# Folding a decoder layer's 64 rows onto both partition halves, from the output projection on

## The chip, the cores and the metric

The kernel runs on all eight cores of one Trainium2 chip. The eight cores share nothing: each computes 64 of the 512 query rows from inputs of its own. The metric is the device time in microseconds of the slowest core; lower is better.

## The reference

One post-norm decoder layer on `x` (2 batches, 256 rows, width 512) with a context of 512 rows per batch. Cut to what matters here:

```python
x = layernorm(x + attn(x))                    # causal, 32 heads of 16, ends in @ Wo.T + bo
x = layernorm(x + xattn(x, ctx))
x = layernorm(x + ffn(x))

def xattn(text, features):                    # one head of width 512
    fn = rmsnorm(features) * fn_w
    Q = rmsnorm(text @ Wq.T + bq) * qn_w
    K = rmsnorm(fn @ Wk.T + bk) * kn_w
    return softmax(Q @ K.T / sqrt(512)) @ fn

def ffn(x):                                   # H = 512, I = 256
    x = bfloat16(x)
    qg, sg = dynamic_quant(x, inv_gate)       # scale = max|x * inv| of a row / 127
    qu, su = dynamic_quant(x, inv_up)
    gate = (qg @ w_gate.T) * sg * s_wgate
    up = (qu @ w_up.T) * su * s_wup
    inter = bfloat16(clip(silu(gate) * up, -10, 10))
    qi, si = dynamic_quant(inter, inv_inter)
    return (qi @ w_down.T) * si * s_wdown
```

A layer norm, a softmax and a quantisation scale each need a sum or a maximum over a whole row.

## The kernel before

A core owns 64 query rows (`TQ`) of one batch. Everything is written out by hand: each engine has one program, in order, and engines wait for each other on semaphores (`done[...]`). There is no loop over data, so the order of the lines is the order of the work.

**Up to the context rows.** Self-attention keys, queries and values (L322 to L359), then eight groups of four heads: `scores`, `turn_probs`, `mix` on TensorE, maxima and head selection on VectorE, exponentials on ScalarE. Woven in are the 512 keys of the cross-attention: `turn_context` turns the context, and `cross_keys(f, part, parts)` (L280) forms a 128-wide block f of the keys as a sum of 12 products of 512 columns, with weights and context each split into a high and a low half (`fp32r`). `cross_keys(2)` and `cross_keys(3)` are left over to be TensorE's work beside the first layer norm.

**From the output projection on**, which is what the change touches, the 64 rows stand in this way:

- `project_out` (L303): 64 rows by 512 columns. The 64 rows stand twice, on partitions 0 to 63 and again on 64 to 127 (`attn` is [KC, 2, TQ], written by `twice`). So a product has weights of 128x128 and a moving operand of 256 columns, one for each of two column halves h, each into its bank. `x + bo` is added as four products with an identity (L311).
- the layer norm (VectorE L671, ScalarE L525): `bn_stats` on each column half, `bn_aggr`, then on ScalarE the root as Ln and Exp; VectorE normalises one half of the columns and ScalarE the other.
- x2 is turned (L394), and the cross-attention queries are formed transposed: 16 products with 128x128 weights and 64 moving columns (L403). `xq_w` and `xq_sq` are made of each of four blocks; `kappa` (a factor per key, L408) and `rho` (a factor per query, L420) are the two RMS norms.
- `cross_scores(h)` (L410): 4 products of 256 columns for each half h of the keys. The scores are scaled, their maximum is taken over 512 columns (L757, L759), ScalarE does the exponential (L603), the probabilities are turned (L428) and multiplied with the context (L435, 8 products of 256 columns).
- x3 is normalised, scaled for gate on partitions 0 to 63 and for up on 64 to 127 (the copies of the rows come in useful here), quantised (L776 to L786), turned (L447) and multiplied. The 8-bit weights times their scales are split into a high half (ScalarE, `gate_up_high`, `high("down")`) and a low half (GpSimd, `low`), so gate and up take 16 products of 256 columns (L454) with weights of 128x64.
- SiLU and the inner quantisation run on 64 partitions by 256 columns (L796 to L808); the down product is L475, with x3 added at L463; the last layer norm and the store follow.

`keep_busy` (L215) issues products of zeros in places where TensorE would wait: 16, 38, 8, 3 and 24 of them.

TensorE executes a product of fp32 operands as two passes, so 8 such products in the code are 16 records in the trace. An fp32r product is one record.

Of the kernel before, what the change touches and what calls it, by code (L numbers as in the profile page):

```python
# [15 lines left out]
F32 = mybir.dt.float32  # L16
# [31 lines left out]
START_BUSY, SOFTMAX_BUSY, QUANT_BUSY, INNER_BUSY = 17, 16, (38, 8, 3), 24  # L48

COLUMNS = 7  # L50
BQ, BK, XBK, XBQ, QNW, KNW, FNW = (KC * i for i in range(COLUMNS))


def decoder_core(nc, a, out):
    pe, act, dve, pool = nc.tensor, nc.scalar, nc.vector, nc.gpsimd

    with ExitStack() as ctx:
# [13 lines left out]
        w["gu"], w["down"], w_hl["gu"], w_hl["down"] = w["wk"], w["wv"], w_hl["wk"], w_hl["wv"]  # L71
        fn = sb("fn", [ST, D])
        rows = sb("rows", [4 * D + I])
        fnw_rows, inv_rows, s_gu_rows, s_down_rows = (rows[:, i * D:(i + 1) * D] for i in range(4))
        inter_rows = rows[0:TQ, 4 * D:4 * D + I]
        cols = sb("cols", [COLUMNS * KC])
        consts = sb("consts", [P + QH + 2 + HALF + QROWS])
        mask_b, ident, ident_b, ones_d = sb("mask_b", [P], BF16), sb("ident", [P]), sb("ident_b", [P], BF16), sb("ones_d", [P])
# [10 lines left out]
        own_sums, attn_raw, attn = sb("own_sums", [TQ, 2]), sb("attn_raw", [TQ]), sb("attn", [KC, 2, TQ])  # L89
# [8 lines left out]
        x2_rows, x3_sum = v[:, 0], v[:, 1]  # L98

        kappa, xs = w["wq"][:, 0], w["wq"][:, 1]  # L100
        sc_n = xs
        y, unscale = w["wq"][0:TQ, 2], w["wq"][0:TQ, 3, 0:TQ]
        later = probs[:].rearrange("p n k -> p (n k)")
        prob, x3 = later[:, 0:S], later[0:TQ, S:S + D]
        e_gate, sig = (later[0:TQ, S + D + i * I:S + D + (i + 1) * I] for i in range(2))
        qkw = sb("qkw", [KC])
        zeros = sb("zeros", [1], BF16)

        x_rows_hl, ident_r = sb("x_rows_hl", [2, D], F32R), sb("ident_r", [P], F32R)
        x_bo, x3b = sb("x_bo", [3, D]), sb("x3b", [D], BF16)  # L110
        x_rows, bo_rows, bv_rows = (x_bo[:, i] for i in range(3))
        x2_t = sb("x2_t", [KC, TQ])
        xq_w, xq_sq = sb("xq_w", [KC, 2, TQ]), k_t[:, 2:4].rearrange("p c l -> p (c l)").rearrange("p (k w t) -> p k w t", k=KC, w=2)
        prob_t = sb("prob_t", [ST, 2, TQ])
        quant, quant_t = sb("quant", [D], BF16), sb("quant_t", [KC, 2, TQ], F32R)
        gated = k_t[0:TQ, 0]
        inter, qi, qi_t = sb("inter", [I], BF16, TQ), sb("qi", [I], BF16, TQ), sb("qi_t", [IC, TQ], F32R)
# [844 lines left out]
```

## Time and profile before

| | |
|---|---|
| median of 2 runs | 93.73 us (93.60 to 93.86) |
| the profiled execution | 94.03 us |
| its span on the slowest core (core 3) | 91.6 us |
| spans of the other cores | 89.3 to 91.6 us |
| TensorE busy | 79.2 us, 86% of the span, 596 products |
| VectorE, ScalarE, GpSimd busy | 47.4, 44.5 and 37.7 us |
| HBM read | 11.54 MB, nearly all of it before 42 us |

The span runs from the first to the last instruction of a core; 2.4 us of the execution lie outside it. Everything below is read on core 3. A matmul's duration in the trace includes the way through the array, and matmuls overlap; so the time that a stream of them takes is read from the chain, where each piece ends where the next begins, and not from the busy time. PEld is TensorE's loading of weights, which runs beside the products. A row's bracket gives the idle time of its engine and what ended it.

### The profile page before, as it was taken

The numbers are of one execution on the slowest core, as the hardware profiler recorded it, in microseconds if no ns is written. First come the engines' busy times: TensorE is split into PE (matmuls) and PEld (weight loads), VectorE is DVE, ScalarE is ACT, GpSimd is POOL, SyncE is SP. The second block draws the span as 40 slices with busy tenths as digits, with TensorE's granted clock in tenths as the row PEclk, the third lists the DMA queues.
The fourth block names the chain that finished last, engine by engine and source line by source line (L and its number), as shares of the span: only waits on it lengthen the run. The fifth ranks groups of instructions, "written<-read, shape, count | busy, mean of one in ns | idle before, by whom it ended". The sixth has DMA issues, their size and how long they took to land.

```text
span 91.6 us, 1587 instructions; the slowest of 8 cores (89.3 to 91.6 us)
## 1 busy us (share of the span) xinstructions
PE 79.2 (86%) x596; PEld 63.2 (69%) x596; DVE 47.4 (52%) x121; ACT 44.5 (49%) x115; POOL 37.7 (41%) x42
## 2 busy tenths in 40 slices
PE   6977979998968499699999999999989999898800
PEld 4666969935845387587688878979868888785500
DVE  0044726589959985846330430340253669767440
ACT  5147412098999197754647293745241043451040
POOL 5300002029507962319909605599992000730000
PEclk9999999999999957999999999999999999999996
DMA  1999999999999999610000000000000000000002
GB/s 15 278 208 330 312 289 302 339 321 347 354 364 337 313 321 328 222 78 2 0 7 0 0 0 0 0 0 0 7 0 0 0 0 0 0 0 0 0 0 57
DMA packets 2774, 11.75 MB, mean 128 GB/s; under 512 B 400, under 2 KB 528, under 8 KB 1872
## 3 DMA queue, kind: packets, MB, share of 16 engines
q1 hardware_dynamic: 2768, 11.67, 39.9%
q8 instruction: 4, 0.07, 0.4%
q14 instruction: 2, 0.02, 0.0%
HBM read 11.54 MB, written 0.13 MB: 127 GB/s over the span
## 4 chain that ended last, share of the span: by engine, by line
PE 52%; DMA 15%; DVE 14%; ACT 10%; SPq 3%; issue 3%; DVEq 0%; ACTq 0%
DMA wv_sb<-wv 15%; PE bank L298 13%; PE bank L218 6%; PE bank L435 4%; DVE fn_sb L728 4%; PE bank L414 4%; PE bank L403 4%; PE bank L315 4%; SPq L186 3%; ACT junk_sb L552 3%; PE bank L242 3%; DVE wv_hl_sb L689 3%; PE bank L277 3%; ACT probs_sb L504 2%; PE bank L230 2%
## 5 line engine op out<-in xcount | busy, mean ns | idle before, releaser
L218 PE MATMUL bank<-zeros_sb 128*128 128x256 bf16 x106 | 14.6, 298 | 0.9 <-DVE zeros_sb L692 0.9
L298 PE MATMUL bank<-fn_hl_sb,xwk_hl_sb 128*128 128x512 f32 x48 | 13.1, 410 | 0.8 <-issue 0.8
L218 PEld LDWEIGHTS bank<-zeros_sb 128*128 128x128 bf16 x106 | 11.0, 107 | 3.3 <-DVE zeros_sb L692 0.9
L828 POOL TENSOR_TENSOR wv_hl_sb<-wv_sb,wv_hl_sb 128x512 fp32r<-128x512 f32 x4 | 5.7, 1441 | 13.9 <-ACT wv_hl_sb L494 13.9
L298 PEld LDWEIGHTS bank<-fn_hl_sb,xwk_hl_sb 128*128 128x128 f32 x48 | 8.6, 188 | 2.8 <-issue 1.1
L828 POOL TENSOR_TENSOR xwk_hl_sb<-xwk_sb,xwk_hl_sb 128x512 fp32r<-128x512 f32 x4 | 5.5, 1405 | 6.5 <-ACT xwk_hl_sb L494 6.5
L504 ACT ACTIVATE probs_sb<-bank,neg_max_sb 128x128 f32<-128x128 f32 (+1 forms) x16 | 6.6, 422 | 2.3 <-DVE neg_max_sb L639 2.3
L330 PE MATMUL bank<-x_hl_sb,wk_hl_sb 128*128 128x256 f32 x48 | 6.6, 295 | 1.1 <-ACT x_hl_sb L494 1.1
L330 PEld LDWEIGHTS bank<-x_hl_sb,wk_hl_sb 128*128 128x128 f32 x48 | 6.1, 190 | 1.9 <-ACT x_hl_sb L494 1.8
L357 PE MATMUL bank<-wv_hl_sb,x_hl_sb 128*128 128x512 f32 x24 | 6.8, 414 | 0.6 <-POOL wv_hl_sb L828 0.4
L494 ACT ACTIVATE wk_hl_sb<-first_sb 128x512 fp32r<-128x512 f32 x8 | 4.8, 629 | 4.8 <-DMA first_sb<-first 4.8
L873 POOL TENSOR_TENSOR xk_sq_sb<-xk_sq_sb 128x512 f32<-128x512 f32 x3 | 3.8, 1278 | 7.4 <-ACT xk_sq_sb L521 7.4
L861 POOL TENSOR_TENSOR first_sb<-first_sb,rows_sb 128x512 f32<-128x512 f32 x4 | 5.1, 1300 | 3.4 <-DMA first_sb<-w_gate_up 3.4
L357 PEld LDWEIGHTS bank<-wv_hl_sb,x_hl_sb 128*128 128x128 f32 x24 | 4.3, 188 | 3.1 <-ACT wv_hl_sb L494 0.9
L490 ACT ACTIVATE st_sb<-st_sb 128x1 f32<-128x1 f32 (+1 forms) x3 | 0.9, 297 | 10.2 <-DVE st_sb L677 10.2
L639 DVE TENSOR_REDUCE neg_max_sb<-bank 128x1 f32<-128x128 f32 (+1 forms) x16 | 4.7, 347 | 1.5 <-PE bank L233 1.5
L494 ACT ACTIVATE probs_t_sb<-bank 128x384 f32<-128x384 f32 x8 | 3.8, 494 | 3.2 <-PE bank L242 3.2
L494 ACT ACTIVATE wv_hl_sb<-wv_sb 128x512 fp32r<-128x512 f32 x6 | 3.3, 618 | 3.9 <-DMA wv_sb<-wv 3.9
L699 DVE TENSOR_TENSOR x_hl_sb<-first_sb,x_hl_sb 128x256 fp32r<-128x256 f32 x4 | 1.7, 426 | 6.6 <-ACT x_hl_sb L494 6.6
L242 PE MATMUL bank<-ident_sb,probs_sb 128*128 128x128 f32 x24 | 4.4, 314 | 0.8 <-DVE v_sb L664 0.8
L866 POOL TENSOR_TENSOR fn_sb<-fn_sb,rows_sb 128x512 f32<-128x512 f32 x4 | 5.0, 1270 | 0.0
L828 POOL TENSOR_TENSOR wk_hl_sb<-first_sb,wk_hl_sb 128x512 fp32r<-128x512 f32 x4 | 4.9, 1266 | 0.0
(144 smaller groups left out, 157.4 us busy)
## 6 DMA issues: line engine op xcount, KB each, us to landing
first_sb<-first SPq DMA_DIRECT2D x4, 384.0 KB, 6.0
rows_sb<-rows SPq DMA_DIRECT2D x1, 1152.0 KB, 26.0
wq_sb<-wq SPq DMA_DIRECT2D x1, 1024.0 KB, 10.5
wv_sb<-wv SPq DMA_DIRECT2D x1, 1024.0 KB, 14.1
fn_sb<-ctx_rows SPq DMA_DIRECT2D x1, 1024.0 KB, 18.4
xwk_sb<-xwk SPq DMA_DIRECT2D x1, 1024.0 KB, 20.2
wo_sb<-wo SPq DMA_DIRECT2D x1, 1024.0 KB, 22.3
xwq_sb<-xwq SPq DMA_DIRECT2D x1, 1024.0 KB, 28.3
```

The lines of the kernel that those rows point to most:

```text
L218: pe.matmul(dst[:, 0:2 * P], zeros[:].to_broadcast([P, P]), zeros[:].to_broadcast([P, 2 * P]), start=True, stop=True)
L242: ins = pe.transpose(t_bank[n % 2][:, k * P:(k + 1) * P], probs[:, n % 4, k * P:(k + 1) * P], ident[:])
L298: ins = pe.matmul(x_bank[f % 2][:], w_hl["xwk"][:, s, k, f * P:(f + 1) * P], fn_hl[:, m, k], start=(i == 0), stop=(i == len(steps) - 1))
L330: ins = pe.matmul(k_bank[c][:, 0:L], w_hl["wk"][:, s, k, c * P:(c + 1) * P], x_hl[:, m, k], start=(k, s, m) == (0, 0, 0), stop=(k, s) == ( ...
L357: ins = pe.matmul(v_bank[t][:], x_hl[:, s, k, t * P:(t + 1) * P], w_hl["wv"][:, m, k], start=(s, m, k) == (0, 0, 0), stop=(m, k) == (1, KC ...
L494: return act.activation(dst, src, ACT.Identity, **kw)
L504: ins = act.activation(probs[:, n % 4, place], s_bank[n][:, place], ACT.Exp, bias=neg_max[:, n, half:half + 1], accum_out=den[:, n, half:h ...
L639: ins = dve.tensor_reduce(neg_max[:, n, half:half + 1], s_bank[n][:, place], AX, ALU.max, negate=True)
L828: pool.tensor_tensor(w_hl[name][:, 1, k], w[name][:, k], f32(w_hl[name][:, 0, k]), ALU.subtract)\
L861: pool.tensor_tensor(w["gu"][:, k], w["gu"][:, k], s_gu_rows, ALU.mult).then_inc(done["gu_scaled"], 1)
L866: pool.tensor_tensor(fn[:, s], fn[:, s], fnw_rows, ALU.mult).then_inc(done["fn_w"], 1)
L873: pool.tensor_tensor(xk_sq[:, 0], xk_sq[:, 0], xk_sq[:, f], ALU.add).then_inc(done["xk_ss"], 1)
```

## The change

The 64 rows no longer stand twice. From the output projection on, columns 0 to 255 of a row stand on partition r and columns 256 to 511 on partition r + 64, in a tile of 128 partitions by 256 columns.

- **Products on column halves.** A product now has weights of 128x64 (the 64 rows once) and writes either partitions 0 to 63 or 64 to 127 of one bank (`side(h)`). The two of a pair stand behind each other in the order.
- **Statistics crossed.** A row's sum or maximum is now on two partitions. Each is crossed by a product with a 128x128 matrix of one or two moving columns: `swap` (exchanges the halves; maximum of the scores, of |x3|, of |inter|), `twin` (adds them; rho and the softmax's denominator) and `fold` (their mean; layer norms). There are eight such products: `fold_stats` three times, rho, `max_other`, `den_sum`, `am_other`, `si_other`.
- **The layer norm** is done by VectorE alone, with one `bn_stats`, the crossing, three small operations and one normalisation of 256 columns.
- **The queries** are formed in rows (8 products of 256 columns) and then turned by two 128x128 transposes. `qkw` moves from the queries to the keys (ScalarE's copy takes it as its scale).
- **kappa** sums its last block on TensorE and not on GpSimd.
- **The softmax** takes scaling and maximum in one instruction (`tensor_tensor_reduce`) and applies rho inside the exponential.
- **Gate, up and down** use their weights unsplit in fp32, so ScalarE's `high` and GpSimd's `low` for them are gone. `x + bo` is one fp32 product and not four fp32r ones.
- **Elementwise work** of the FFN is 128 partitions by 128 columns where it was 64 by 256.
- `keep_busy` is now 5 and 9, then 9, 25 and 9, then 14 and 5.

```diff
+        ident, swap, twin, fold = wide[:, 0:P], wide[:, TQ:TQ + P], sb("twin", [P]), sb("fold", [P])
...
                 for h in range(2):
-                    ins = pe.matmul(o_bank[h][:, 0:F2], flat(attn[:, c]), w["wo"][:, c, half(h)], start=False, stop=(c == KC - 1))
+                    ins = pe.matmul(o_bank[side(h), 0:F2], attn[:, c], w["wo"][:, c, half(h)], start=False, stop=(c == KC - 1))
...
+            def fold_stats(n):
+                pe.wait_ge(done["stats"], n)
+                pe.matmul(ln_sums[n - 1], fold[:], mv, start=True, stop=True).then_inc(done["folded"], 1)
...
-            for c in range(KC):
-                for k in range(KC):
-                    ins = pe.matmul(xq_bank[c][:, 0:TQ], w["xwq"][:, k, c * P:(c + 1) * P], x2_t[:, k], start=(k == 0), stop=(k == KC - 1))
-                ins.then_inc(done["xq_summed"], 1)
+            for j in range(2):
+                pe.wait_ge(done[("x2_t_dve", "x2_t_act")[j]], 1)
+                for h in range(2):
+                    for g in range(2):
+                        ins = pe.matmul(xq_bank[side(g), 0:F2], x2_t[:, j, h], w["xwq"][:, 2 * h + j, half(g)],
+                                        start=(j, h) == (0, 0), stop=(j, h) == (1, 1))
+            ins.then_inc(done["xq_summed"], 1)
...
+            pe.wait_ge(done["rho_ss"], 1)
+            pe.matmul(rho_sum, twin[:], rho_ss, start=True, stop=True).then_inc(done["rho_summed"], 1)
+            keep_busy(SOFTMAX_BUSY[0], spare_bank)
+            pe.wait_ge(done["xmax"], 1)
+            pe.matmul(max_other, swap, xm, start=True, stop=True).then_inc(done["xmax_other"], 1)
...
-                    ins = pe.matmul(dst[0:TQ, 0:I], quant_t[:, k, which], w_hl["gu"][:, part, k, which * I:(which + 1) * I],
-                                    start=(i == 0), stop=(i == 2 * KC - 1))
+                        ins = pe.matmul(dst[side(part), 0:P], quant_t[:, which, j, h], w["gu"][:, k, which * I + part * P:which * I + (part + 1) * P],
+                                        start=(k == 0), stop=(k == KC - 1))
...
-                for h in range(2):
-                    sums(h)
-                    ins = dve.bn_stats(bn[0:parts, 6 * h:6 * (h + 1)], src(h))
-                own(ins)
-                dve.bn_aggr(mv[0:parts], bn[0:parts]).then_inc(done["var"], 1)
+                own(dve.bn_stats(bn, src))
+                dve.bn_aggr(mv, bn).then_inc(done["stats"], 1)
+                dve.wait_ge(done["stats"], n)
+                dve.wait_ge(done["folded"], n)
+                sums = ln_sums[n - 1]
+                own(dve.tensor_tensor(off, mv[:, 0:1], sums[:, 0:1], ALU.subtract))
+                dve.scalar_tensor_tensor(var, off, off, sums[:, 1:2], ALU.mult, ALU.add).then_inc(done["var"], 1)
+                own(dve.tensor_copy(mean, sums[:, 0:1]))
...
+            dve.tensor_tensor_reduce(sc_n, sc_bank[:, 0:F2], kappa, 1.0, -3.0e38, ALU.mult, ALU.max, xm).then_inc(done["xmax"], 1)
...
+            dve.scalar_tensor_tensor(neg_max_rho, max_other, xm, neg_rho, ALU.max, ALU.mult).then_inc(done["xmax_both"], 1)
```

How the order of the instructions moves is seen at two places. On TensorE, from the output projection to the cross-attention scores, before (`wo` and `xwq` are the projections' weights, `xk` the keys, `zeros` a product of `keep_busy`; the shape is that of the output):

```order
L311 MATMUL bank<-x_rows_hl_sb,ident_r_sb 128x256 x4
L315 MATMUL bank<-wo_sb,attn_sb 128x256 x8
L298 MATMUL bank<-fn_hl_sb,xwk_hl_sb 128x512 x12
L394 MATMUL bank<-ident_sb,v_sb 128x64 x4
L298 MATMUL bank<-fn_hl_sb,xwk_hl_sb 128x512 x12
L403 MATMUL bank<-x_t_sb,xwq_sb 128x64 x16
L408 MATMUL bank<-xk_sq_sb,ones_d_sb 128x512
L414 MATMUL bank<-xk_sb,xq_w_sb 128x256 x4
L420 MATMUL bank<-ones_d_sb,k_t_sb 128x1 x4
L414 MATMUL bank<-xk_sb,xq_w_sb 128x256 x4
```

And now:

```order
L315 MATMUL bank<-x_bo_sb,wide_sb 128x256
L319 MATMUL bank<-wo_sb,attn_sb 64x256 x8
L304 MATMUL bank<-fn_hl_sb,xwk_hl_sb 128x512 x4
L325 MATMUL bank<-st_sb,fold_sb 128x2
L304 MATMUL bank<-fn_hl_sb,xwk_hl_sb 128x512 x12
L329 MATMUL bank<-wide_sb,v_sb 128x128 x2
L304 MATMUL bank<-fn_hl_sb,xwk_hl_sb 128x512 x8
L413 MATMUL bank<-xwq_sb,x_t_sb 64x256 x8
L420 MATMUL bank<-xk_sq_sb,ones_d_sb 64x256 x2
L423 MATMUL bank<-xk_sq_sb,ones_d_sb 64x256 x2
L428 MATMUL bank<-wide_sb,wq_sb 128x128 x2
L435 MATMUL bank<-xk_sb,xq_t_sb 64x256 x8
```

The 24 products of the cross keys are the same. The crossing of the first layer norm (L325) stands after 4 of them and x2's transposes (L329) after 16. The products of 128x64 and 128x256 outputs have become products with 64 output partitions, and two transposes (L428) are new ahead of the scores.

On VectorE, the second layer norm up to the outer quantisation, before (`v` holds the sum and x2, `st` is the tile of small statistics):

```order
L768 SCALAR_TENSOR_TENSOR v_sb<-bank,st_sb,v_sb 128x256
L675 BN_STATS st_sb<-v_sb 128x6
L677 BN_AGGR st_sb<-st_sb 128x2
L680 SCALAR_TENSOR_TENSOR st_sb<-st_sb 128x1
L685 TENSOR_SCALAR x3b_sb<-v_sb,st_sb 128x256
L776 TENSOR_TENSOR wq_sb<-x3b_sb,rows_sb 128x256 x2
L778 TENSOR_REDUCE st_sb<-wq_sb 128x1
L779 TENSOR_SCALAR st_sb<-st_sb 128x1
L781 RECIPROCAL st_sb<-st_sb 128x1
```

And now:

```order
L775 SCALAR_TENSOR_TENSOR v_sb<-bank,st_sb,v_sb 128x256
L679 BN_STATS st_sb<-v_sb 128x6
L680 BN_AGGR st_sb<-st_sb 128x2
L684 TENSOR_TENSOR st_sb<-st_sb,bank 128x1
L685 SCALAR_TENSOR_TENSOR st_sb<-st_sb,bank 128x1
L686 COPY st_sb<-bank 128x1
L689 TENSOR_SCALAR x3b_sb<-v_sb,st_sb 128x256
L781 TENSOR_TENSOR wq_sb<-x3b_sb,rows_sb 128x256 x2
L783 TENSOR_REDUCE st_sb<-wq_sb 128x2
L786 TENSOR_TENSOR st_sb<-st_sb,bank 128x2
L787 TENSOR_SCALAR st_sb<-st_sb 128x2
L788 RECIPROCAL st_sb<-st_sb 128x2
```

Before, L768 and L675 stood there once for each column half. They stand there once now, and in exchange the operations L684 to L686 and L786 are new; L684 and L786 wait for a crossing on TensorE.

## Rows read from the trace of the kernel before

**Rows 1.** Windows, core 3: length, busy us of PE, PEld, DVE, ACT, POOL; PEclk
```profile
38.70:66.30 27.60, 27.59 (x197) 22.69 (x198) 8.51 (x23) 14.70 (x33) 18.11 (x15) 1.00 0.03 9
...
72.80:91.60 18.80, 13.24 (x109) 10.44 (x107) 11.24 (x35) 5.47 (x13) 2.70 (x2) 0.96 0.03 7
```

**Rows 2.** The chain that ended last, mostly TensorE's pieces: start, us, what
```profile
47.37 0.46 PE bank L311 x4
47.84 3.45 PE bank L315 x16
51.29 2.81 PE bank L298 x12
...
57.49 3.52 PE bank L403 x32
61.00 0.91 PE bank L408 x2
61.92 1.73 PE bank L414 x8
63.65 0.79 PE bank L420 x8
64.43 1.85 PE bank L414 x8
...
67.54 1.11 ACT probs_sb L603 x4
...
69.05 3.72 PE bank L435 x16
...
79.06 1.14 PE bank L454 x8
```

**Rows 3.** Timeline, core 3: products on parts of the array
```profile
17.19 0.65 PE L230 MATMUL bank<-k_t_sb,q_heads_sb 64*128 64x256 f32 x4
...
41.99 0.20 PEld L251 LDWEIGHTS bank<-shares_sb,consts_sb 128*64 128x64 f32 x4 [0.36 <-issue]
41.99 0.34 PE L251 MATMUL bank<-shares_sb,consts_sb 128*64 128x64 f32 x4
...
42.26 0.56 PE L261 MATMUL bank<-probs_t_sb,v_sb 128*32 128x64 f32 x24
```

**Rows 4.** Groups by shape, 46 to 92 us: records | busy us, mean ns | idle
```profile
L435 PE MATMUL bank<-fn_sb,prob_t_sb 128*128 128x256 f32 x16 | 3.7, 386 | 0.0
...
L261 PE MATMUL bank<-probs_t_sb,v_sb 128*32 128x64 f32 x17 | 0.5, 220 | 0.0
```

**Rows 5.** Timeline, core 3: the maximum of the cross-attention's softmax
```profile
66.30 0.48 DVE L757 SCALAR_TENSOR_TENSOR wq_sb<-bank,st_sb,wq_sb 128x256 f32<-128x256 f32 x1 [0.66 <-PE bank L414]
66.82 0.69 DVE L759 TENSOR_REDUCE st_sb<-wq_sb 128x1 f32<-128x512 f32 x1
```

**Rows 6.** Timeline, core 3: a statistic that goes through TensorE
```profile
76.78 0.15 DVE L779 TENSOR_SCALAR st_sb<-st_sb 128x1 f32<-128x1 f32 x1
...
76.99 0.28 PE L440 MATMUL bank<-st_sb,ident_sb 128*64 128x1 f32 x2
```

**Rows 7.** Timeline, core 3: second layer norm, between sum and normalised rows
```profile
73.79 0.21 DVE L677 BATCH_NORM_AGGREGATE st_sb<-st_sb 128x2 f32<-128x12 f32 x1
74.03 0.30 ACT L490 ACTIVATE st_sb<-st_sb 128x1 f32<-128x1 f32 x1 [4.58 <-DVE st_sb L677]
74.36 0.20 ACT L491 ACTIVATE st_sb<-st_sb 128x1 f32<-128x1 f32 x1
74.75 0.41 DVE L685 TENSOR_SCALAR x3b_sb<-v_sb,st_sb 128x256 bf16<-128x256 f32 x1
```

**Rows 8.** Timeline, core 3: VectorE operations of 128 and of 256 elements
```profile
54.41 0.29 DVE L747 COPY x_t_sb<-bank 128x128 f32<-128x128 f32 x1 [1.11 <-PE bank L394]
...
80.79 0.48 DVE L796 TENSOR_SCALAR k_t_sb<-bank,st_sb 64x256 f32<-64x256 f32 x1 [0.87 <-ACT probs_sb L617]
...
86.29 0.90 DVE L675 BATCH_NORM_STATS2 st_sb<-bank 64x6 f32<-64x256 f32 x2 [0.78 <-PE bank L475]
```

More of the change, by code:

```diff
@@ L289, in cross_keys @@
                         pe.wait_ge(done["xk"], f - 1)
-                for i in range(part * len(steps) // parts, (part + 1) * len(steps) // parts):
+                for i in range(first, last):
                     s, m, k = steps[i]
@@ L299, in cross_keys @@
                                     start=(i == 0), stop=(i == len(steps) - 1))
-                if part == parts - 1:
+                if last == len(steps):
                     ins.then_inc(done["xk_summed"], 1)
@@ new lines, in _ @@
+            for j in range(2):
+                pe.wait_ge(done["xq_b"], j + 1)
+                pe.transpose(xqt_bank[j][:, 0:P], xq_b[:, block_of(j)], ident).then_inc(done["xq_turned"], 1)
+            pe.wait_ge(done["xk"], KC)
+            for j in range(2):
+                pe.wait_ge(done[("xq_t_dve", "xq_t_act")[j]], 1)
+                for h in range(2):
+                    for g in range(2):
+                        ins = pe.matmul(sc_bank[side(g), 0:F2], xq_t[:, j, h], xk[:, 2 * h + j, half(g)],
+                                        start=(j, h) == (0, 0), stop=(j, h) == (1, 1))
@@ new lines, in _ @@
+            pe.wait_ge(done["qi"], 1)
+            pe.transpose(qit_bank[:].bitcast(BF16)[:, 0:P], qi[:], ident_b[:]).then_inc(done["qi_turned"], 1)
+            pe.wait_ge(done["down_scaled"], IC)
+            pe.wait_ge(done["qi_t"], 1)
+            for k in range(IC):
+                for h in range(2):
+                    ins = pe.matmul(down_bank[side(h), 0:F2], qi_t[:, k], w["down"][:, k, half(h)], start=False, stop=(k == IC - 1))
+            ins.then_inc(done["down_summed"], 1)
+            fold_stats(3)
@@ L605, in _ @@
-            act.wait_ge(done["prob_turned"], 2)
-            copy(prob_t[:, K2:ST], chunks_twice(two_chunks(probt_bank[1]))).then_inc(done["prob_t_act"], 1)
-            layer_norm(2, P, x3b[:, half(1)], x3_sum[:, half(1)], "x3b_act")
+            rsqrt(rho, rho_log, rho_sum, 1.0 / D, eps_rms, ln_scale).then_inc(done["rho"], 1)
+            act.wait_ge(done["rho"], 1)
+            act.wait_ge(done["xmax_both"], 1)
+            act.activation(prob, sc_n, ACT.Exp, scale=rho, bias=neg_max_rho).then_inc(done["prob"], 1)
@@ L609, in _ @@
+            act.wait_ge(done["prob_turned"], 1)
+            copy(prob_t[:, 0].rearrange("p g t -> p (g t)"), probt_bank[0][:, 0:P]).then_inc(done["prob_t_act"], 1)
+            root_of_var(2)
             act.wait_ge(done["iv"], 1)
-            copy(xs[:, half(1)], xs[:, half(1)], scale=iv, bias=magic).then_inc(done["rounded_act"], 1)
-            act.wait_ge(done["down_scaled"], IC)
-            for k in range(IC):
-                high("down", k)
+            copy(xs[:, 1], xs[:, 1], scale=iv[:, 1:2], bias=magic).then_inc(done["rounded_act"], 1)
@@ L742, in _ @@
             select_heads(3)
[L744 to L752 removed]
+            dve.wait_ge(done["o_summed"], 1)
```

460 lines of the change are left out of this document (215 added, 245 removed).

## The prediction

> **What bounds the kernel now.** I read the windows first. Between 38.7 and 66.3 us TensorE is busy 27.59 of 27.60 us, at full clock (2.4 GHz) [rows 1]: in this stretch the kernel is as long as TensorE's list of work. After that it is no longer so: from 72.8 us on VectorE has 11.24 busy us and TensorE 13.24 of 18.8 [rows 1], and most of TensorE's are products of zeros. Then I read the chain that ended last. It runs through TensorE from 47.37 us to the end of the scores at 66.28 [rows 2], and then from engine to engine: maximum (VectorE), exponential (ScalarE), transposes, the product with the context, layer norm, quantisation. So a microsecond taken from TensorE's list counts fully ahead of 66.3 us; behind it a microsecond counts where it is taken from the chain of dependent small steps, and each added step costs its whole latency.
>
> Two things must be known that the change rests on.
>
> First, do two products with 64 output partitions run at the same time? The trace has such products. L261 makes 24 records of 128x32 weights and 64 fp32 columns, on four column groups of the array in turn; all start and end within 0.56 us [rows 3], and a single one lasts 0.22 [rows 4], so the starts lie within 0.34 us. By L315, where 16 passes of 256 columns take 3.45 us, so 0.216 each [rows 2], a pass of 64 columns is 0.054, and 24 of them in a row would be 1.3 us. They went nearly four abreast. L230 has 256 columns, two row halves of the array and no column halves: four passes in 0.65 us where 4 x 0.216 = 0.86 plus the way through the array would be over 1.0 [rows 3]. I take a pair on column halves as 0.216 us for 256 columns.
>
> Second, what does a change between whole-array and half-array products cost? L251 starts at 41.99 and its weight load had sat idle 0.36 us "<-issue" [rows 3]; a pass of the cross keys before it is 0.234 us (L298: 2.81 us for 12) [rows 2]. So about 0.1 us is lost, and the first weight load, elsewhere hidden, stands open for 0.05 more: 0.15 us per change. The Trainium skill, "TensorEngine Tiling (Array Packing)", section Tiling Modes, says that changing the tiling mode drains the engine. It gives the direction that speaks against this change; the rows give the size of about 0.1 us, and by the rule with a drain as long as a product's full way it would be the third rival below.
>
> **The stretch up to the scores** (TensorE's list, 47.37 to 66.28). Before, without the 24 cross-key products and x2's transposes, which stay: 0.46 + 3.45 + 3.52 + 0.91 + 1.73 + 0.79 + 1.85 = 12.71 us [rows 2]. Now:
> - x + bo, one fp32 product of two passes: 0.43.
> - the output projection, 16 passes in 8 pairs: 8 x 0.216 = 1.73.
> - the layer norm's crossing: 0.25 of TensorE's time. The rest of the layer norm is covered: sum, crossing, root and normalisation take some 2.6 us from the end of the projection (worked out below), and 16 cross-key products take 16 x 0.234 = 3.7 before TensorE asks for x2. If that cover were gone it would cost the difference; 1 us is to spare.
> - the queries, 8 pairs: 1.73. kappa, 4 pairs: 0.86.
> - two transposes of the queries, 4 passes of 128 columns: 4 x 0.108 = 0.43, and then the copy to SBUF, which nothing covers: 0.29 [rows 8] and signalling, 0.4. The bias add ahead of them hides behind kappa.
> - the scores, 8 pairs: 1.73. rho's four products (0.79) are gone from between.
> - five changes between whole and half array: 0.75.
> Sum 8.3 us, so **-4.4**. ScalarE and GpSimd only lose work here (the weights' splits), and kappa no longer needs GpSimd's last sum.
>
> **From the scores to the end of the context product** (66.30 to 72.77 before). Maximum: before L757's second half and L759, 0.48 + 0.69 and gaps, 1.24 [rows 5]. Now `tensor_tensor_reduce`, which the trace of before doesn't have; it reads as L757 does, so at least 0.48, and at most a product and a reduction of their own, 1.2. I take 0.7, nearer the lower end, since it is one pass over 256 elements and a read of the accumulator. Then comes a crossing.
>
> *A crossing* has one neighbour in the trace, L440: VectorE's L779 ends at 76.93, the product starts at 76.99 and is through 0.28 later, 77.27 [rows 6]. That is 0.34 with weights of 64 columns; the new ones have 128 and two passes, so two loads of twice the length. I take 0.45 with the signal, at least 0.35, at most 0.7.
>
> Beside it runs rho: crossing, Ln, Exp (0.30 and 0.20 by [rows 7]) and a sign, 1.35 us behind the scores, about as long as 0.7 + 0.45. One small operation joins them, 0.2: together 1.55, so +0.3. Exponential, transposes and copies took 1.5 us (67.54 to 69.05 [rows 2]) and take about as long now: one exponential of 256 in place of two, one behind the other, but no overlap with the transposes. The context product was 3.72 [rows 2] and is 8 pairs, 1.73, with the denominator's product in its middle (0.2) and two changes of the array: 2.25. Sum +0.3 - 1.5 = **-1.2**.
>
> **Layer norm and outer quantisation** (72.77 to 79.06). Before 72.77 to 76.78, 4.01 us, up to the end of the reduction [rows 2, 6]. Now: sum 0.48, `bn_stats` 0.45, aggregation 0.21, gaps 0.1; crossing 0.45; difference and variance, two operations of 0.16, 0.4 with waits; ScalarE and signals 0.65 and normalisation 0.41 [rows 7]; two scalings 0.8 and the reduction 0.69 as before. 4.7, so +0.7. From there to the first gate product it was 76.78 to 79.06, 2.28. Now a crossing and one more small operation (+0.65), but gate waits for one half of the turned tile, that of its own operand, and no filler products stand ahead: 2.55, +0.3. Together **+1.0**.
>
> **Gate, up, SiLU.** The gate products took 1.14 [rows 2]; 16 passes of 128 columns in 8 pairs are 0.87. Behind them six VectorE operations of 64x256 become 128x128: 0.48 becomes 0.3 and 0.42 becomes 0.29 (0.29 is what 128 elements take, the fixed part stays [rows 8]), and ScalarE's exponential is as much shorter. Halved width takes off 0.1 to 0.2 each, not half. **-0.85**.
>
> **Inner scale, down, last layer norm.** Crossing and maximum +0.65. Four pairs for down and one `bn_stats` for two (0.45 for 0.90 [rows 8]) against an x3 product and a transpose of twice the width: -0.2. The last layer norm has its crossing and two small operations and loses ScalarE's share: +0.6. **+1.05**.
>
> Sum: -4.4 - 1.2 + 1.0 - 0.85 + 1.05 = -4.4 us against the profiled execution of 94.03: 89.6. The median before is 0.3 lower than that execution, so 89.3 us.
>
> **Rivals.**
> 1. *Crossings and changes are cheap.* Five crossings are open on the chain (maximum, two layer norms, both scales); at 0.35 they save 0.5, ten changes of the array that cost only the 0.05 of the load save 1.0, and a reduce of 0.5 saves 0.2: 87.6 us. For it: L251's weights loaded quickly once started. Against: its 0.36 of idleness [rows 3].
> 2. *The clock.* The granted clock is 1.00 from 38.7 to 66.3 us and 0.96 over the last stretch [rows 1], in which TensorE is little used: it falls on this core. The change lowers the filler products from 89 to 76 and adds waits. Half clock in one stretch of some 3.4 us would cost up to 1.7 us where TensorE binds, less elsewhere: 91.0.
> 3. *Each half-array stretch waits for the array to run empty.* A 256-column product takes 0.39 from start to end [rows 4], so ten changes at 0.39 in place of 0.15 add 2.4, and crossings at 0.6 add 0.75: 92.4, within 2% of before. For it: the skill's rule. Against: L261's start right behind L251, 0.27 after it [rows 3].
> 4. *The halves do not overlap* (the other side). Then 8 + 8 + 4 + 8 + 8 + 16 x 0.5 + 4 pairs cost 0.216 more each: 48 x 0.216 = 10.4, of which perhaps 1 hides: 98.7, slower. The gain of 4.4 us is used up where four tenths of the overlap are missing (4.4 / 10.4). For it: L251 with two column halves shows 0.34 for four passes of 64 columns, which doesn't tell 2 from 1 abreast, as its loads need that time anyway. Against: L261, with four groups.
>
> **The numbers.** Forecast as summed 0.52; rival 1 0.20; rival 2 0.10; rival 3 0.12; rival 4 0.06. Range: below, rival 1 with some luck in the cover, 87.0; above, rival 3 nearly whole, 92.0. Faster by over 2% (about what a measurement of this kernel tells from no change), so under 91.9, holds in the forecast, rival 1 and rival 2: 0.82. Within 2%: rival 3, 0.12. Slower 0.06.
>
> **What would show it.** In the changed profile: the chain's pieces of the output projection, queries, scores and context near 1.73 us each (3.5 would be rival 4); TensorE's list ending at about 61.9 and not 66.3; idle time "issue" of TensorE's loads of 0.3 to 0.4 at each change to half products (0.6 would be rival 3); 0.45 from VectorE's aggregation to its next operation; VectorE and ScalarE steps behind the context product longer by about 1.2 us in total; PEclk 1.00 from 40 us to the down product. The forecast is wrong if a transpose's copy or rho, which I count as nearly covered, opens up by more than half a microsecond, or if the fused reduction is far over 1.2 us.

## The result, and the profile after

| | before | after |
|---|---|---|
| median | 93.73 us (10 runs, 93.06 to 94.79) | 89.09 us (11 runs, 87.86 to 93.56) |
| ratio of after to before | | 0.9459, 95% interval 0.9402 to 0.9515 |
| profiled execution | 94.03 us, slowest core's span 91.6 | 87.78 us, slowest core's span 86.0 |
| span's parts on core 3: start to the output projection's first product | 47.21 | 46.33 |
| from there to the store's issue ("the tail" below) | 41.72 | 37.34 |
| from the store's issue to the end | 2.7 | 2.3 |

Faster by 5.4%; the forecast was 89.3 us. The medians are over all runs, while the ratio leaves out runs in which some cores were slowed at a lower granted clock, so the two differ a little. Nearly all of the change acts on the tail, which is 4.38 us shorter where the forecast had 4.4. The tail of after is 37.33 to 37.40 us on all eight cores. The stretch ahead of it varies from core to core and from execution to execution, and has its part below, with the clock. In these two executions it gave another 0.9 us, the end 0.3, and 0.65 us of the 6.25 between them lie outside the spans; the medians are 4.64 apart.

Windows of core 3 after (columns as in [rows 1]), then the chain that ended last (start, us, what):

```profile
38.70:60.40 21.70, 21.34 (x176) 14.97 (x174) 5.88 (x20) 9.74 (x24) 14.66 (x12) 1.00 0.01 2
67.20:86.00 18.80, 11.71 (x108) 8.64 (x107) 9.71 (x37) 2.98 (x9) 0.00 (x0) 0.98 0.02 8
```

```profile
46.49 0.43 PE bank L315 x2
46.92 1.88 PE bank L319 x16
48.80 1.13 PE bank L304 x4
49.93 0.12 PE bank L325 x2
...
52.91 0.22 PE bank L329 x2
53.13 1.85 PE bank L304 x8
54.98 1.88 PE bank L413 x16
56.86 0.43 PE bank L420 x4
57.29 0.43 PE bank L423 x4
57.72 0.27 PE bank L428
...
58.45 1.95 PE bank L435 x16
60.40 0.33 PE bank L439 x2
...
63.22 1.08 PE bank L453 x8
64.31 0.31 PE bank L457 x2
64.62 1.04 PE bank L453 x8
```

The stretch up to the scores is still TensorE's list (busy 21.34 of 21.70 us), and this list is shorter. Sixteen passes of the output projection take 1.88 us where [rows 2] had 3.45, the queries 1.88 for 3.52, the scores 1.95 for 1.73 + 1.85: pairs on column halves go two abreast (TensorE runs both products of a pair at once). The scores' first VectorE operation starts at 60.44; before it was 66.30. Behind it TensorE is no longer the limit, and small steps count:

```profile
60.44 0.42 DVE L762 CUSTOM_DVE_ANT_0 wq_sb<-bank,wq_sb 128x256 f32<-128x256 f32 x1 [2.13 <-PE bank L435]
60.79 0.08 DVE L762 DVE_READ_ACCUMULATOR2_ANT st_sb<- 128x1 f32 x1
...
61.56 0.22 DVE L767 SCALAR_TENSOR_TENSOR st_sb<-bank,st_sb 128x1 f32<-128x1 f32 x1
...
66.74 0.18 DVE L680 BATCH_NORM_AGGREGATE st_sb<-st_sb 128x2 f32<-128x6 f32 x1
66.97 0.38 PE L325 MATMUL bank<-st_sb,fold_sb 128*128 128x2 f32 x2 [0.22 <-DVE st_sb L680]
...
67.46 0.16 DVE L684 TENSOR_TENSOR st_sb<-st_sb,bank 128x1 f32<-128x1 f32 x1 [0.55 <-PE bank L325]
```

That is the timeline of core 3 after. The first two rows are `tensor_tensor_reduce`, through 0.43 us after its start, where [rows 5] had 0.48 and 0.69. The last three are a crossing: VectorE ends at 66.92 and goes on at 67.46, so 0.54 us.

The tail in stages, each from the start of one instruction to the start of another on core 3 (output projection's first product; scores' first VectorE operation; x3's sum; gate's first product; the operation that makes `si`; the store's issue):

| stage | before | after | change | forecast |
|---|---|---|---|---|
| output projection to scores | 19.09 | 14.11 | -4.98 | -4.4 |
| to the end of the context product | 6.51 | 5.31 | -1.20 | -1.2 |
| layer norm and outer quantisation | 6.25 | 7.49 | +1.24 | +1.0 |
| gate, up, SiLU | 4.37 | 3.63 | -0.74 | -0.85 |
| inner scale, down, last layer norm | 5.50 | 6.80 | +1.30 | +1.05 |
| tail | 41.72 | 37.34 | -4.38 | -4.4 |

Every stage has the forecast's sign. That the sum hits to 0.02 us is luck: the first stage gave 0.6 us more and the last three together took 0.6 more than was put down. The overlap, the crossings, the splits and the zero products are taken apart by runs below. The fused reduction and the narrower elementwise work are not; what they gave is read from the two traces alone.

### The profile page after: what moved, and what is told of

Read it like the earlier page. It is cut to its first block, busy times and chain, and to the rows that moved or that the text cites. A ratio compares the mean times of both kernels' runs of the same rounds, so it can differ in the third digit from the quotient of the medians.

```text
span 85.8 us, 1556 instructions; the slowest of 8 cores (84.7 to 86.0 us)
## 1 busy us (share of the span) xinstructions
PE 71.1 (83%) x588; PEld 52.4 (61%) x588; DVE 42.5 (50%) x125; ACT 37.7 (44%) x102; POOL 28.3 (33%) x37
## 4 chain that ended last, share of the span: by engine, by line
PE 38%; DVE 20%; DMA 16%; ACT 13%; issue 5%; SPq 4%; DVEq 0%; ACTq 0%
DMA wv_sb<-wv 16%; PE bank L304 14%; SPq L193 4%; DVE fn_sb L730 4%; ACT junk_sb L570 3%; ACT probs_sb L525 3%; DVE wv_hl_sb L693 3%; PE bank L453 2%; PE bank L478 2%; PE bank L435 2%; PE bank L413 2%; PE bank L319 2%; DVE neg_max_sb L645 2%; PE bank L267 2%; PE bank L248 2%
## 5 line engine op out<-in xcount | busy, mean ns | idle before, releaser
L224 PE MATMUL bank<-zeros_sb 128*128 128x256 bf16 x93 | 13.4, 300 | 0.9 <-DVE zeros_sb L696 0.9
L224 PEld LDWEIGHTS bank<-zeros_sb 128*128 128x128 bf16 x93 | 9.8, 111 | 3.2 <-DVE zeros_sb L696 0.9
L511 ACT ACTIVATE st_sb<-st_sb 128x1 f32<-128x1 f32 x3 | 0.9, 294 | 11.5 <-DVE st_sb L685 11.5
L515 ACT ACTIVATE wk_hl_sb<-first_sb 128x512 fp32r<-128x512 f32 x4 | 2.5, 632 | 5.2 <-DMA first_sb<-first 5.2
L248 PE MATMUL bank<-wide_sb,probs_sb 128*128 128x128 f32 x24 | 3.7, 277 | 0.8 <-DVE v_sb L670 0.8
L840 POOL TENSOR_TENSOR wv_hl_sb<-wv_sb,wv_hl_sb 128x512 fp32r<-128x512 f32 x2 | 3.0, 1508 | 4.0 <-ACT wv_hl_sb L515 4.0
L351 PE MATMUL bank<-first_sb,wq_sb 128*128 128x64 f32 x32 | 3.8, 276 | 0.6 <-DMA wq_sb<-wq 0.6
L542 ACT ACTIVATE xk_sq_sb<-bank,cols_sb 128x512 f32<-128x512 f32 x4 | 2.7, 686 | 3.4 <-PE bank L304 3.4
```

What stands on the lines that cost most here:

```text
L224: pe.matmul(dst[:, 0:2 * P], zeros[:].to_broadcast([P, P]), zeros[:].to_broadcast([P, 2 * P]), start=True, stop=True)
L248: ins = pe.transpose(t_bank[n % 2][:, k * P:(k + 1) * P], probs[:, n % 4, k * P:(k + 1) * P], ident)
L351: ins = pe.matmul(q_bank[c][:, 0:TQ].rearrange("p (b t) -> p b t", b=KT), w["wq"][:, k, c * P:(c + 1) * P], own, start=(k == 0), stop=(k = ...
L515: return act.activation(dst, src, ACT.Identity, **kw)
L840: pool.tensor_tensor(w_hl[name][:, 1, k], w[name][:, k], f32(w_hl[name][:, 0, k]), ALU.subtract)\
```

## Experiments

All kernels below are edits of the changed kernel. Their medians are set beside the kernel before on the same chip; the tail, which the cores of one profile share within 0.1 us where the clock is the same, tells more than the medians, whose intervals reach some 1% to either side.

### What the crossings cost

Four open crossings replaced by the half row's own statistic (second and third layer norm, |x3|, |inter|), the products still issued; then the same for the first layer norm and the scores' maximum. Both kernels leave out part of each statistic, so their result is no longer the layer's.

```diff
-                dve.wait_ge(done["folded"], n)
-                sums = ln_sums[n - 1]
+                if n == 1:
+                    dve.wait_ge(done["folded"], n)
+                sums = ln_sums[0] if n == 1 else mv
...
-            dve.wait_ge(done["am_other"], 1)
-            own(dve.tensor_tensor(am_both, am, am_other, ALU.max))
+            own(dve.tensor_tensor(am_both, am, am, ALU.max))
```

> The changed kernel, but VectorE does not wait for four of the crossings and uses its own half's statistic instead: second and third layer norm, the maximum of x3 and of inter (so these statistics are those of half a row; the products on TensorE and all VectorE operations are still issued). Theory (these four stand open on the chain, 0.54 us from the end of one VectorE operation to the start of the next in the trace against 0.04 between neighbours): 4 x 0.5 = 2.0 us less than the changed kernel, about 87.0. Rival (another engine's work, ScalarE's or TensorE's fillers, stands behind the crossing and takes its place): under 0.7 us less.

Measured: 87.00 us (5 runs), ratio to before 0.9318 (0.9207 to 0.9428); tail 35.32, so -2.02, 1.01 in the third stage and 1.02 in the fifth.

> The changed kernel, but VectorE does not wait for the other two crossings, that of the first layer norm and that of the scores' maximum (half-row statistics in both; products still issued). Theory (the first is covered by 16 cross-key products, the second by rho's chain, which is as late): 0 to 0.2 us less than the changed kernel, 88.9 to 89.1. Rival (every crossing costs its 0.5 us): 1.0 less, 88.1.

Measured: 87.99 us (4 runs), ratio 0.9424 (0.9301 to 0.9547); tail 37.33. So four crossings cost 0.50 us each and two cost nothing: the first hides behind the cross keys, the maximum's behind rho, through which the chain goes.

### Do the halves overlap, and when

The same products in another order: all of one column half, then all of the other, at every place with pairs. Then, in a kernel of its own, also one zero product on the whole array between the halves, nine in all (the two lines `if h` and `keep_busy` of the diff are that kernel's alone).

```diff
-                for h in range(2):
-                    ins = pe.matmul(o_bank[side(h), 0:F2], attn[:, c], w["wo"][:, c, half(h)], start=False, stop=(c == KC - 1))
+                    for h in range(2):
+                        if h:
+                            keep_busy(1, bank[3])
+                        for i in range(KC):
...
+                            ins = pe.matmul(o_bank[side(h), 0:F2], attn[:, i], w["wo"][:, i, half(h)], start=False, stop=(i == KC - 1))
```

> The changed kernel with the loops of all seven groups of half-array products turned round: first all products of partitions 0 to 63, then all of 64 to 127, so no two neighbours lie on different column halves. Same products, same weights, same result. Theory (the saving on TensorE is the overlap of the two halves): each of 48 pairs costs about 0.216 us more (gate and up 16 pairs at half that, counted as 8), 10.4 us, less about 1 that hides: about 98.5 us, and pieces of 3.5 us in the chain for projection, queries, scores and context where the changed kernel has 1.9. Rival (the saving comes from the rows no longer standing twice and from smaller weight loads, not from overlap): within 1 us of the changed kernel, 88 to 90.

Measured: 93.85 us (10 runs), ratio 0.9981 (0.9916 to 1.0047); tail 42.33, +5.0 and not about 10. Its chain on the slowest core:

```profile
46.70 2.79 PE bank L320 x16
...
55.67 2.14 PE bank L413 x13
57.82 0.06 PE bank L420
57.88 0.16 PE bank L413
...
65.73 1.94 PE bank L452 x8
67.67 0.31 PE bank L456 x2
67.98 1.89 PE bank L452 x8
...
84.48 1.10 PE bank L495 x8
```

The output projection takes 2.79, neither 1.88 (all pairs abreast) nor 3.60 (one by one: 3.45 as before and the 0.15 by which 1.88 exceeds 8 x 0.216): between three and four of the sixteen passes, 0.81 / 0.216, were still done beside others. L420's first products belong to half 0 and stand behind all of L413's half 1 in the program, yet end among them. So the engine does not need the pair to be neighbours; it starts a product of the free half from a little further down its queue. The down product (L495) agrees: it has only four passes for each half, and takes 1.10 us in this order as it does in pairs. The context product, which has the denominator's whole-array product (L456) between its halves, is fully serial: 1.94 + 1.89.

> As serial_halves (all products of one column half, then all of the other), and between the two a product of zeros over the whole array, nine of them, so that the second half's products can't begin beside the first's. Theory (a pair of 256-column passes costs 0.216 us more if it doesn't overlap, and serial_halves lost only half of that because the engine ran the second half beside the tail of the first): every group of 8 passes on one half takes 1.9 us, as the context product did in serial_halves; 10.4 us for the 48 pairs and 9 x 0.35 for the whole-array products, less about 1 that hides, so 49 to 50 us from the output projection to the store where the changed kernel has 37.3; about 101 us. Rival (overlap is worth only what serial_halves lost, 5 us): 45.5, 97.

Measured: 101.13 us (2 runs), ratio 1.0812 (1.0708 to 1.0917); tail 50.82, +13.5. Its chain at the output projection:

```profile
47.66 1.87 PE bank L322 x8
49.53 0.21 PE bank L224
49.75 1.87 PE bank L322 x8
```

Eight passes alone take 1.87, what sixteen take in the changed kernel. A zero product costs 0.35: its own 0.21, and 0.14 by which the eight passes behind it exceed 8 x 0.216. Nine of them are 3.1 us; the other 10.4 is the full price of the overlap. The first stage shows what that means for the change. It takes 21.91 us here, 7.80 more than in the changed kernel, and 28 pairs at 0.216 (6.05) and five zero products (1.75) are exactly that. So without overlap and without zero products the new layout would need about 20.2 us for this stage, more than the 19.09 of the kernel before: the overlap is the whole gain of -4.98, and pays for the rest of the change there too. The estimate is from these figures; no run has it by itself.

### Two places where TensorE's order cost time

The denominator's product ahead of the context products, instead of in their middle:

```diff
+            pe.wait_ge(done["den"], 1)
+            pe.matmul(den_sum, twin[:], xden, start=True, stop=True).then_inc(done["den_summed"], 1)
             for j in range(2):
...
-                if j == 0:
-                    pe.wait_ge(done["den"], 1)
-                    pe.matmul(den_sum, twin[:], xden, start=True, stop=True).then_inc(done["den_summed"], 1)
```

> The changed kernel with the product that crosses the softmax's denominator issued ahead of the context products and not in their middle, so that two changes between whole and half array are gone from between them; the result is the same. Theory (a change costs 0.1 to 0.15 us and the product 0.2, and it fits into the wait for the turned probabilities): the context stage from 63.2 to 65.7 us is 0.3 us shorter, 0.2 to 0.4 less in all, 88.8. Rival (the array changes for free, or the reduction for the denominator comes too late and holds the context products back): no change, or 0.2 more.

Measured: 88.71 us (4 runs), ratio 0.9465 (0.9307 to 0.9624), not told apart from the changed kernel by time; tail 36.94, -0.40, all in the second stage. Timeline of core 3:

```profile
61.91 0.38 PE L449 MATMUL bank<-st_sb,twin_sb 128*128 128x1 f32 x2
62.22 1.95 PE L455 MATMUL bank<-fn_sb,prob_t_sb 128*64 128x256 f32 x16
```

The product hides in the time in which the probabilities are copied, and the context's sixteen passes take 1.95 in one stretch. In its middle, with two changes of the array, they took 1.08 + 0.31 + 1.04.

The second place is the inner row's transpose. In the changed kernel's timeline the row is ready at 78.51, but its transpose L491 stands behind the x3 product L489:

```profile
78.28 0.23 DVE L818 TENSOR_SCALAR qi_sb<-k_t_sb 128x128 bf16<-128x128 f32 x1
...
78.50 0.67 PE L489 MATMUL bank<-probs_sb,wq_sb 128*128 128x256 f32 x2 [0.46 <-ACT wq_sb L515]
...
79.01 0.22 PE L491 MATMUL bank<-ident_b_sb,qi_sb 128*128 128x128 bf16 x1
```

The run puts L491's two lines ahead of the wait for `x3`.

> The changed kernel with one edit: TensorE turns the quantized inner row (ready at 78.51 us on core 3) ahead of the product that adds x3 (78.50 to 79.01 by the program's order), instead of behind it. Theory: the transpose was held by its place in TensorE's order alone, so the end comes about 0.4 us earlier: tail 36.9 us. Rival: the x3 product then ends later, beside the down projection's first products, and the saving is given back: tail 37.3 us.

Measured: 88.10 us (4 runs), ratio 0.9433 (0.9355 to 0.9510); tail 36.91, -0.43. Its theory holds: the x3 product fits into the time in which VectorE copies the turned row.

### The weights' splits, which the change also removes

ScalarE's high halves and GpSimd's low halves of gate/up and down again, which nothing reads; then ScalarE's alone.

```diff
+            for k in range(KC):
+                pool.wait_ge(done["gu_hi"], k + 1)
+                low("gu", k, "gu_lo")
...
+            for k in range(IC):
+                pool.wait_ge(done["down_hi"], k + 1)
+                low("down", k, "down_lo")
```

> The changed kernel with the removed splits of the FFN weights put back as work without a user: ScalarE's high halves and GpSimd's low halves of gate, up and down, in their old places (the products still take the unsplit weights, so the result is the same). Forecast's theory (they were covered before, their removal gave nothing): 37.3 us from the output projection to the store as in the changed kernel, plus 0.1 at most. Rival (ScalarE's 4 us or GpSimd's access to SBUF beside VectorE were on the path, and the removal is part of the gain): 0.5 to 1.5 us more.

Measured: 89.47 us (4 runs), ratio 0.9549 (0.9494 to 0.9605). The tail is 37.8 us on six cores, +0.43, all of it in the fourth stage; on cores 1 and 6 it is 38.8, with the granted clock at half beside the down product. Timeline of core 3 in the fourth stage:

```profile
73.39 2.50 POOL L851 TENSOR_TENSOR wv_hl_sb<-wv_sb,wv_hl_sb 128x512 fp32r<-128x512 f32 x2 [8.88 <-ACT wv_hl_sb L515]
...
73.99 0.68 DVE L810 TENSOR_TENSOR st_sb<-st_sb 128x1 f32<-128x1 f32 x1
74.71 1.33 DVE L700 TENSOR_SCALAR probs_sb<-v_sb,st_sb 128x256 f32<-128x256 f32 x1
```

Without the splits the same two operations of VectorE take:

```profile
73.40 0.15 DVE L799 TENSOR_TENSOR st_sb<-st_sb 128x1 f32<-128x1 f32 x1
73.59 0.41 DVE L689 TENSOR_SCALAR probs_sb<-v_sb,st_sb 128x256 f32<-128x256 f32 x1
```

A 128x1 product goes from 0.15 to 0.68 and a 128x256 operation from 0.41 to 1.33 while GpSimd works, and the next one waits behind them.

> Half of the run splits_back: ScalarE again writes the high halves of the gate/up and down weights (nothing reads them), GpSimd writes no low halves. With both, SiLU to inner row took 0.43 us longer on six cores. Theory: the cost is GpSimd's work beside VectorE: in that run VectorE's 128x1 product took 0.68 us instead of 0.15 and its 128x256 layer norm operation 1.33 us instead of 0.41 while GpSimd multiplied 128x512 tiles from 73.39 to 75.89 us. So here both take 0.15 and 0.41 again and the tail from the output projection's first product to the store's issue is 37.34 us on every core. Rival: the cost is ScalarE's 1.13 us ahead of the gate's exponential, and the tail stays at 37.8 us.

Measured: 88.77 us (4 runs), ratio 0.9530 (0.9412 to 0.9648); tail 37.33 on all cores, L810 0.15 and L700 0.41 again. So it is GpSimd's work, not ScalarE's.

The Trainium skill, "SBUF — State Buffer", section "Who interferes with whom", has a VectorE instruction with two SBUF inputs share GpSimd's read port; its section "SBUF: two separate sides" makes that pair an exclusive lock, for VectorE's faster two-port forms too. L810 has two such inputs, and the trace agrees: it ends at 74.67, when the first of the two GpSimd operations is about over, and L700 ends at 76.04, just behind the second (75.89). Whether L700 ran in a two-port form no run shows.

The kernel before had the same GpSimd work in this stage, but met it otherwise:

```profile
78.08 0.14 DVE L789 TENSOR_TENSOR st_sb<-bank,st_sb 64x1 f32<-64x1 f32 x1
78.37 2.70 POOL L828 TENSOR_TENSOR wv_hl_sb<-wv_sb,wv_hl_sb 128x512 fp32r<-128x512 f32 x2 [9.02 <-ACT wv_hl_sb L494]
...
79.16 0.76 DVE L685 TENSOR_SCALAR probs_sb<-v_sb,st_sb 64x512 f32<-64x512 f32 x1
```

Its small product L789 stood earlier in VectorE's order and had ended before GpSimd began (it also took one input from PSUM, which therefore was not put to the test). Only L685 ran beside GpSimd, and VectorE still waited 0.87 us for ScalarE afterwards [rows 8].

### Products of zeros and the clock

All zero products from the scores on removed (5, 9, 9, 25, 9, 14 and 5 of them).

> The changed kernel without any product of zeros from the scores on (76 of them removed). Theory (they only hold TensorE's clock; behind the context product TensorE is idle for most of the time, so the clock falls to 1.2 GHz and gate, up and down and the crossings run at half rate): half clock on all cores from about 70 us on, 1.5 to 3 us more from the output projection on, 91. Rival (the clock holds without them, or falls where little depends on it): less than 0.5 us more, or slightly less, as no filler stands ahead of a crossing.

Measured: 93.46 us (9 runs), ratio 0.9940 (0.9889 to 0.9990); tail 41.2 to 42.1 us on the eight cores, +3.9 to +4.8. Windows of core 0, columns as before:

```profile
60.00:66.00 6.00, 3.23 (x22) 1.76 (x22) 2.28 (x8) 0.88 (x2) 0.00 (x0) 1.00 0.01 3
66.00:74.00 8.00, 3.10 (x24) 2.67 (x26) 4.98 (x18) 1.10 (x3) 0.00 (x0) 0.55 0.00 0
74.00:84.00 10.00, 5.87 (x32) 3.63 (x29) 3.75 (x15) 1.39 (x4) 0.00 (x0) 0.50 0.00 0
```

TensorE is busy 3.2 of 6 us, then the clock falls to its lower level (1.2 GHz). On this core and two others it stays there; on the other five it came back for 1 to 3 us and fell again. The expected 1.5 to 3 us was too little. On core 0 gate and up take 3.70 us for 1.98, the down product 1.99 for 1.10 and three crossings 0.2 us more each. That is 3.2 us already, all named in the expectation; the x3 product, with 1.19 for 0.67, comes on top, and on the cores where the clock fell earliest the context product was slower too. These products that compute nothing are worth as much as the whole change.

The clock also fell ahead of the tail. This is shown below on the changed kernel's core 3, beside core 0 of a kernel that has ten more zero products there.

```diff
             mix(0)
+            keep_busy(10, bank[2])
             turn_context(0)
```

> The changed kernel with ten products of zeros where TensorE waits for the scaled context rows (about 1.3 us, ahead of the context's transposes at about 30 us). Theory (the half-clock stretch that some cores show from 30 to 35 us follows the thin TensorE work ahead of it, and it is what makes the slowest core late at the output projection, 45.2 us without it and 46.3 to 47.2 with it): no core shows half clock between 20 and 80 us, the slowest core is 0.5 to 1.3 us earlier, 88.0 us. From the output projection on the same 37.3 us as the changed kernel. Rival (the lateness is the transfers' and the clock only goes with it): no change, or 0.1 us more.

Measured: 88.25 us (6 runs), ratio 0.9408 (0.9352 to 0.9465); tail 37.34. Timeline of core 3 in the changed kernel, then windows of it, then the same windows of core 0 with the ten products:

```profile
30.50 1.93 PE L283 MATMUL bank<-wide_sb,fn_sb 128*128 128x128 f32 x8 [1.29 <-DVE fn_sb L730]
```

```profile
29.00:30.60 1.60, 0.31 (x16) 0.15 (x6) 1.60 (x4) 0.03 (x1) 1.60 (x2) 1.00 0.99 314
30.60:34.00 3.40, 3.40 (x16) 3.07 (x18) 3.02 (x9) 2.84 (x8) 0.97 (x1) 0.50 0.96 312
```

```profile
29.00:30.60 1.60, 1.60 (x34) 1.26 (x34) 1.60 (x2) 0.34 (x1) 1.60 (x3) 1.00 1.07 316
30.60:34.00 3.40, 3.18 (x32) 2.44 (x30) 3.07 (x10) 2.68 (x8) 1.28 (x1) 1.00 0.92 306
```

After 1.29 us in which TensorE waited for VectorE's context tile, the clock is at half for 3.4 us. Over the window 28 to 38 us this shows on 21 of the 96 cores of the twelve profiles without the ten products (4 of 8 before the change, 1 of 8 after it), and on none of the 16 with them. The output projection of the 21 starts at 46.71 us in the median, that of the other 75 at 45.31. The slowest core sets the time, so one such core can be enough. That the ten products shorten the median cannot be told from this run's interval; that they prevent the fall is what 0 of 16 against 21 of 96 suggests.

### Together

The three edits that helped or seemed to: denominator first, transpose first, ten zero products. The changed kernel was timed beside it.

> The changed kernel with three edits: the denominator's product ahead of the context products, the transpose of the inner row ahead of the residual's product x3 (it stands behind it in program order, and the inner row was ready at 78.51 us while its transpose began at 79.01), and ten zero products on the whole array ahead of the first transpose of the context, in the stretch where one core's clock had fallen. Theory, by the sum of single effects: from the output projection's first product to the store's issue 37.34 - 0.40 (denominator, measured alone) - 0.4 (transpose: 0.50 us earlier less a product of 0.2 us that now follows it) = about 36.5 us, no core at half clock between 20 and 80 us, time 87.3 to 87.5 us median, about 1.2 to 1.5 us under the changed kernel in the same rounds. Rival: the x3 product is what the layer norm waits for next, so that the transpose's lead is given back, 36.9 us and about 87.9.

Measured: 86.62 us (6 runs, 86.22 to 88.63), ratio to before 0.9267 (0.9211 to 0.9322); tail 36.52 on every core; no core below full clock between 20 and 80 us.

> The changed kernel itself, unaltered, timed again on the chip and in the rounds of the other three kernels of this call, as their control. 37.34 us from the output projection's first product to the store's issue on every core; median time 88 to 89.1 us.

Measured: 88.44 us (4 runs, 87.50 to 93.90), ratio 0.9481 (0.9342 to 0.9620); tail 37.34. The interval of the three edits lies below that of the changed kernel's first timing (0.9402 to 0.9515). The tail accounts for 0.82 us of the difference, and the two profiled executions, 86.72 and 87.50 us, are no further apart than that. The 1.8 us between the medians is more; where the rest comes from is not settled, and the median of four runs from 87.50 to 93.90 is a loose one.

## Why the prediction was right, point by point

- **Overlap on column halves: right.** Three main steps at 1.88, 1.88 and 1.95 us for 1.73 each plus a change of the array. Rival 4 is excluded, and its price of 10.4 us for 48 pairs was sound: it is what the barred order cost beyond its nine zero products.
- **The stretch up to the scores: -4.98, not -4.4.** Right in mechanism; these terms were mis-sized.
  - "without the 24 cross-key products and x2's transposes, which stay": they did not stay as they were. They took 6.20 us before and 5.88 after (without the change of the array behind the projection), so -0.32. x2's transposes are two where four were, 0.22 for 0.39, and the four worked on half the rows of the array (`64*128` in the line below), so that the twelve cross-key passes behind them took 3.00 us where twelve took 2.81 [rows 2].
  - "Two transposes of the queries, 4 passes" and "five changes between whole and half array: 0.75" were 1.18 together and took 0.98 (0.15, 0.19, 0.15, 0.27 and 0.22 on the chain). A transpose is one record here, not two, and only the first stands on the chain.
  - "The layer norm's crossing: 0.25 of TensorE's time" was 0.12. The copy was 0.46 for 0.4.

  Together -0.59. L394 before:

```profile
54.03 0.46 PE L394 MATMUL bank<-ident_sb,v_sb 64*128 64x64 f32 x4
```

- **What a change of the array costs: 0.15 us, about right.** Going in, 0.15 stands open at the output projection and at the queries (1.88 - 1.73). Coming back it costs about as much: four cross-key passes behind the projection take 1.13 us, where four in an unbroken row took 0.93 in the kernel before, and the weight load behind this change sat idle 0.39 us (lines below: the chain before, the timeline after). Rival 1's 0.05 was too little, and rival 3's 0.39, for a change that waits for the array to run empty, too much: its 92.4 us did not come. The rule of the Trainium skill ("TensorEngine Tiling (Array Packing)", Tiling Modes), that a change of mode drains the engine, agrees with this in direction.

```profile
44.56 0.93 PE bank L298 x4
```

```profile
48.73 0.77 PEld L304 LDWEIGHTS bank<-fn_hl_sb,xwk_hl_sb 128*128 128x128 f32 x4 [0.39 <-issue]
```

- **To the context product: -1.20 as forecast, by luck in the terms.** `tensor_tensor_reduce` was 0.43, below the lower bound of 0.48; it did not matter, since rho's way ended last: rho and its sign were through 1.14 us behind the scores, where 1.35 was forecast, and with the joining operation 1.39 for 1.55. The context products with the denominator in their middle took 2.43, not 2.25.
- **Crossings: 0.54 us, not 0.45**, with 0.50 in total effect. The four open ones are some 0.3 us of the 0.49 that the third and fifth stages took beyond the forecast. The five open ones counted in rival 1 were four: the maximum's was covered.
- **The third stage: +1.24, not +1.0.** The layer norm up to the reduction's end took 0.78 more, for 0.7 forecast, and from there to the first gate product it was 2.74 us, not 2.55.
- **The fifth stage: +1.30, not +1.05.** Its crossing with the maximum was +0.71 for 0.65 and the last layer norm +0.66 for 0.6. The step that missed most is "against an x3 product and a transpose of twice the width: -0.2": it was -0.08. The order puts the transpose behind the product; turned round it would have been 0.43 better, by the run.
- **The gate: -0.74, not -0.85.** From the first gate product to VectorE's first operation with the up product it was 2.24 us before and is 2.08 now, so -0.16 and not the -0.27 of 0.87 for 1.14: this operation waits for all 32 passes of both operands, 1.98 us. The six narrower operations gave the rest as forecast, -0.58.
- **The splits.** "ScalarE and GpSimd only lose work" is true up to the scores, but for the fourth stage the forecast named no effect; left in, they would have cost this layout 0.43 us, where VectorE had 0.87 us to spare before.
- **The clock (rival 2)** did not cost the tail anything that shows. The zero products held it up to the down product; behind that it fell on one core at about 82 us, a microsecond ahead of its store, and on the others behind theirs. The tails of all eight are within 0.07 us of each other. It fell on one core ahead of the tail, as it had on four cores before.

## What to carry to other kernels

Folding half-used rows onto the free partitions pays where TensorE's list is the limit, and each row statistic behind it that must cross costs 0.5 us unless something else is later: count both from the chain. Place products on opposite column halves next to each other (half-array products one by one gain nothing), and keep whole-array products out of such a run; move them to where TensorE waits. When a change takes work off an engine, look again for what stood beside it: a port shared with VectorE, or the TensorE clock.

## What the runs showed of the hardware

- Products on opposite column halves overlap even when they are not neighbours, for between three and four passes of 256 columns (sixteen passes in 2.79 us instead of 3.60, eight in 1.10 in either order), and one whole-array product between them ends that (1.87 + 0.21 + 1.87).
- A change between the whole array and column halves cost 0.15 us going in, and coming back four passes took 1.13 us for 0.93.
- A 128x1 VectorE product of two SBUF operands took 0.68 us beside a GpSimd product of 128x512, and 0.15 alone.
- The time without any zero products in the tail was 93.46 us against 88.25 to 89.09 with them: the lower clock, once it came at 63 to 69 us, stayed to the end on three cores and came back only for 1 to 3 us on the other five.
